# A dense six-expert layer beside an FFN, turned into a resident FFN and 37 gathered blocks for the two chosen experts

## The diff under test

The FFN and the experts become two stages.

In the first, all FFN weights lie in SBUF as BF16 after one load, and 8 chunks of 512 tokens go through it. The router runs one chunk ahead. It ranks the tokens of each expert by a matmul with a triangle of ones, and scatters (token, probability) to a table in device memory, in rows of 128 slots. Normalized tokens are stored as BF16. FFN plus residual is stored to the output. Meanwhile the expert weights are cast to BF16 from device memory to device memory.

In the second stage there are 37 blocks of 256 slots, a fixed number that is enough for any spread of 8192 choices over six experts. Blocks are taken in turn from the front and the back of the list, with one weight buffer each; a block whose expert is that of the block before it on its side skips the load by an index that is out of bounds. A block gathers its tokens' rows, transposes them by DMA, runs the upper layer (256 columns), both a gelu and a silu pass, one of which has a scale of zero, the sum of the two on VectorE, the lower layer (512 columns), and adds its rows to the output by an indirect DMA with an add. The layout of the weights and the bias tables are prepared ahead by reshaping the inputs; the old functions are replaced as a whole.

```diff
+NB = 37
+NQ = 2 * NB
+SEQ = [t // 2 if t % 2 == 0 else NB - 1 - (t - 1) // 2 for t in range(NB)]
...
+            def up(c):
+                xo = xt0(c)
+                for f in range(NF):
+                    n = NF * c + f
+                    if c == 0:
+                        for gi, (f0, _) in enumerate(W1G):
+                            if f0 == f:
+                                t.wait_ge(d_w1[gi], 16)
+                    if f == 0:
+                        if c == 0:
+                            t.wait_ge(a_pe, 4)
+                        else:
+                            t.wait_ge(d_xt, 64 * c)
+                            t.wait_ge(v_he, 4 * min(c + 1, NCH))
+                            if c == 1:
+                                t.wait_ge(v_y, 6)
+                    if n >= 3:
+                        t.wait_ge(a_h, n - 2)
+                    if c == 1 and f == 4:
+                        logits(1)
+                    if c == 1 and f == 14:
+                        ranks(1)
+                    if c == NCH - 1 and f == 26:
+                        table()
+                    for k in range(KD):
+                        mm = t.matmul(UPB[n % 3][:, :],
+                                      big[:, O_W1 + f * 1024 + k * 128:O_W1 + f * 1024 + (k + 1) * 128],
+                                      big[:, xo + k * 512:xo + (k + 1) * 512], start=(k == 0), stop=(k == KD - 1))
+                    mm.then_inc(s_up, 1)
...
+            def down_first():
+                router_h(0, 0)
+                router_h(0, 1)
+                for f in range(NF):
+                    if f == 3:
+                        router_h(0, 2)
+                        router_h(0, 3)
+                    if f == 17:
+                        logits(0)
+                    if f == 24:
+                        ranks(0)
+                    if f == 27:
+                        router_h(1, 0)
+                        router_h(1, 1)
+                    for gi, (f0, _) in enumerate(W2G):
+                        if f0 == f:
+                            t.wait_ge(d_w2[gi], 16)
+                    if f == 0:
+                        t.wait_ge(a_h, NF)
+                    for i in range(3):
+                        for h in range(2):
+                            mm = down_mm(2 * i + h, i, h, f)
+                            if f == NF - 1:
+                                mm.then_inc(s_dn, 1)
...
+            def down(c):
+                r = c + 1
+                for j in range(8):
+                    if r < NCH:
+                        if j == 0:
+                            router_h(r, 0)
+                            router_h(r, 1)
+                        if j == 1:
+                            router_h(r, 2)
+                            router_h(r, 3)
+                        if j == 5:
+                            logits(r)
+                        if j == 7:
+                            ranks(r)
+                    hn = 8 * c + j
+                    if j == 0:
+                        t.wait_ge(a_h, NF * (c + 1))
+                    t.wait_ge(v_y, dn_free(hn))
+                    for f in range(NF):
+                        mm = down_mm(hn, j // 2, j % 2, f)
+                    mm.then_inc(s_dn, 1)
+            def e_upper(b):
+                w = E_W1[b % 2]
+                x0 = E_XT[b % 2]
+                t.wait_ge(g_w1[b % 2], 16 * (b // 2 + 1))
+                t.wait_ge(g_xt[b % 2], 32 * (b // 2 + 1))
+                for q in range(6):
+                    if b:
+                        t.wait_ge(a_p2, 6 * (b - 1) + q + 1)
+                    elif q == 0:
+                        t.wait_ge(a_h, NF * NCH)
+                    elif q == 3:
+                        t.wait_ge(v_y, 63)
+                    elif q == 4:
+                        t.wait_ge(v_y, 64)
+                    elif q == 5:
+                        t.wait_ge(v_tb, 2)
+                    for j in range(2):
+                        f = 2 * q + j
                         for k in range(KD):
+                            mm = t.matmul(EB[q][:, j * 256:(j + 1) * 256],
+                                          big[:, w + f * 1024 + k * 128:w + f * 1024 + (k + 1) * 128],
+                                          big[:, x0 + k * 256:x0 + (k + 1) * 256], start=(k == 0), stop=(k == KD - 1))
+                    mm.then_inc(e_up, 1)
+            def e_down(b):
+                w = E_W2[b % 2]
+                h0 = E_G[b % 2]
+                t.wait_ge(g_w2[b % 2], 16 * (b // 2 + 1))
+                for j in range(4):
+                    i, h = j // 2, j % 2
+                    m = 4 * b + j
+                    if m >= 2:
+                        t.wait_ge(v_o, m - 1)
+                    for f in range(FE):
+                        if j == 0 and f % 4 == 0:
+                            t.wait_ge(v_hs, 3 * b + f // 4 + 1)
+                        mm = t.matmul(ED[h][:, :], big[:, h0 + f * 256 + i * 128:h0 + f * 256 + (i + 1) * 128],
+                                      big[:, w + f * 1024 + h * 512:w + f * 1024 + (h + 1) * 512],
+                                      start=(f == 0), stop=(f == FE - 1))
+                    mm.then_inc(e_dn, 1)
...
+            up(0)
+            down_first()
+            for c in range(1, NCH):
+                up(c)
+                down(c)
+            e_upper(0)
+            for b in range(1, NB):
+                e_upper(b)
+                e_down(b - 1)
+            e_down(NB - 1)
...
+            def e_pass(b, gelu, last):
+                pv = prmv[b % 3]
+                col = 0 if gelu else 1
+                dst = E_G[b % 2] if gelu else E_S[b % 2]
+                for q in range(6):
+                    if not last:
+                        a.wait_ge(e_up, 6 * b + q + 1)
+                        if q % 2 == 0 and b >= 2:
+                            a.wait_ge(v_hs, 3 * (b - 2) + q // 2 + 1)
+                    if gelu and b >= 2 and q == 0:
+                        a.wait_ge(e_dn, 4 * (b - 1))
+                    for j in range(2):
+                        f = 2 * q + j
+                        bo = (b % 2) * 24 + col * 12 + f
+                        mm = a.activation(big[:, dst + f * 256:dst + (f + 1) * 256], EB[q][:, j * 256:(j + 1) * 256],
+                                          AF.Gelu if gelu else AF.Silu, bias=bb[:, bo:bo + 1],
+                                          scale=pv[:, col:col + 1])
+                    mm.then_inc(a_p2 if last else a_p1, 1)
...
+            def e_out(b, j):
+                i, h = j // 2, j % 2
+                q = 2 * b + i
+                v.wait_ge(e_dn, 4 * b + j + 1)
+                v.wait_ge(v_b2, q + 1)
+                o = obv(q)[:, h * 512:(h + 1) * 512]
+                v.scalar_tensor_tensor(o, ED[h][:, :], pS[:, q:q + 1], o, op0=ALU.mult, op1=ALU.add).then_inc(v_o, 1)
...
+            def e_add(b, j):
+                v.wait_ge(a_p1, 6 * b + 2 * j + 2)
+                v.wait_ge(a_p2, 6 * b + 2 * j + 2)
+                g0 = E_G[b % 2] + j * 1024
+                s0 = E_S[b % 2] + j * 1024
+                v.tensor_add(big[:, g0:g0 + 1024], big[:, g0:g0 + 1024], big[:, s0:s0 + 1024]).then_inc(v_hs, 1)
...
+            def turn_xg(b):
+                sp.wait_ge(g_xg[b % 2], 32 * (b // 2 + 1))
+                if b >= 2:
+                    sp.wait_ge(e_up, 6 * (b - 1))
+                else:
+                    sp.wait_ge(s_up, NF * NCH)
+                dst = big[:, E_XT[b % 2]:E_XT[b % 2] + 2048].rearrange("p (k s) -> p k s", k=KD)
+                for i in range(2):
+                    o = (b % 2) * 2048 + i * 1024
+                    sp.dma_start_transpose(dst[:, :, i * 128:(i + 1) * 128],
+                                           r1buf[:, o:o + 1024]).then_inc(g_xt[b % 2], 16)
...
+            def scatter_slots(r):
+                g.wait_ge(v_sl, r + 1)
+                if r == 0:
+                    g.wait_ge(d_ti, 16)
+                for k in range(2):
+                    for i in range(4):
+                        o = (r % 2) * 16 + (k * 4 + i) * 2
+                        s = (r % 2) * 8 + k * 4 + i
+                        g.indirect_dma_start(tabA[:, :], bass.IndirectOffsetOnAxis(ap=sli[:, s:s + 1], axis=0),
+                                             rec[:, o:o + 2], None).then_inc(d_tb[r % 2], 16)
...
+            def cast_piece(n):
+                tab, rest = n % 2, n // 2
+                x, half = rest // 2, rest % 2
+                src, dst = (dE1, ws1) if tab == 0 else (dE2, ws2)
+                cs = slice(half * 6144, (half + 1) * 6144)
+                rows = slice(x * 128, (x + 1) * 128)
+                g.dma_start(dst[rows, cs].rearrange("p (a b) -> p a b", b=2048),
+                            src[rows, cs].rearrange("p (a b) -> p a b", b=2048)).then_inc(d_ec, 16)
...
+            def get_w(dst, src, b, s, idx):
```

(252 more changed lines are left out.)

1230 lines of the change are left out of this document (593 added, 637 removed).

## The computation

```python
xn = layernorm(x)
h = gelu(layernorm(xn @ r1_w + r1_b) * ln_g + ln_b)
p = softmax((h @ r2_w + r2_b) / temp + route_bias)
top_v, top_i = top_k(p, 2)
probs = zeros_like(p).at[arange(n)[:, None], top_i].set(top_v)
hh = einsum('nd,edf->enf', xn, W1) + b1[:, None, :]          # 6 experts, f = 1536
act = where(even, gelu(hh), silu(hh))
eo = einsum('enf,efd->end', act, W2) + b2[:, None, :]
x = x + einsum('ne,end->nd', probs, eo) + relu(xn @ fW1 + fb1) @ fW2 + fb2
```

## Baseline

| | |
|---|---|
| median time (3 runs, 3235.04 to 3255.34) | 3240.58 us |
| the profiled execution's own time | 3241.66 us |
| its span on the slowest core (cores 3216.6 to 3240.1) | 3240.1 us |
| TensorE busy (PE) | 3010.7 us, 93% |
| ScalarE busy (ACT) | 792.1 us, 24% |
| VectorE busy (DVE) | 561.8 us, 17% |
| GpSimd busy (POOL) | 38.6 us, 1% |
| moved by DMA | 540.43 MB, mean 167 GB/s |
| chain that ended last | PE 76%, DMA 14%, SyncE's sequencer 5% |

### One profiled run, no edit

One profiled execution on the slowest core, in us unless ns is written; L12 is line 12 of the kernel. 1 busy time (PEld: TensorE's weight loads), 2 busy tenths in 40 slices (PEclk: granted clock), 3 DMA queues, 4 the chain that ended last, 5 costly groups with the idle time before them and its releaser, 6 DMA issues.

```text
span 3240.1 us, 35685 instructions; the slowest of 8 cores (3216.6 to 3240.1 us)
## 1 busy us (share of the span) xinstructions
PE 3010.7 (93%) x13653; PEld 1352.1 (42%) x13930; DVE 561.8 (17%) x879; ACT 792.1 (24%) x1243; POOL 38.6 (1%) x50
## 2 busy tenths in 40 slices
PE   1849979999889999999999999999999999999998
PEld 0313434444434444444444444444444444444444
DVE  0201121111211112211221112211122112211111
ACT  1311212312223222232223222232222322221121
POOL 0000000000000000000000000000000000000000
PEclk8869989999999999999999999999999999999999
DMA  7659999999965334452435425353344434343332
GB/s 160 134 110 179 191 179 200 250 217 230 200 209 189 146 153 162 174 193 114 185 160 198 153 104 204 131 194 143 128 163 173 169 117 184 158 172 130 156 156 104
DMA packets 131843, 540.43 MB, mean 167 GB/s; under 512 B 65391, under 2 KB 66648, under 8 KB 112480
## 3 DMA queue, kind: packets, MB, share of 16 engines
q10 hardware_dynamic: 19872, 354.55, 28.0%
q0 software_dynamic: 40480, 110.13, 18.6%
q1 hardware_dynamic: 71328, 73.45, 8.4%
HBM read 537.04 MB, written 71.30 MB: 188 GB/s over the span
## 4 chain that ended last, share of the span: by engine, by line
PE 76%; DMA 14%; SPq 5%; issue 2%; ACT 1%; DVE 1%; DVEq 0%; ACTq 0%; POOLq 0%
PE psCD L362 18%; PE psEF L362 18%; PE psB L337 12%; PE psA L337 12%; PE psH L337 12%; SPq L689 5%; DMA scr<-w1buf 4%; DMA w1buf<-aW 4%; DMA w1buf<-scr 2%; PE psG L272 1%; DMA oac<-x 1%; DMA w2buf<-fW 1%; DMA w1buf<-fW 1%; SPq L698 1%; DMA y<-oac 1%
## 5 line engine op out<-in xcount | busy, mean ns | idle before, releaser
L362 PE MATMUL psCD<-w2buf,H_sb 128*128 128x512 bf16 x3264 | 744.1, 381 | 9.3 <-DVE oac L656 3.0
L362 PE MATMUL psEF<-w2buf,H_sb 128*128 128x512 bf16 x3251 | 739.1, 379 | 4.4 <-issue 0.5
L337 PE MATMUL psH<-xnT,w1buf 128*128 128x512 bf16 x2130 | 519.3, 384 | 48.4 <-DMA w1buf<-aW 26.9
L337 PE MATMUL psB<-xnT,w1buf 128*128 128x512 bf16 x2124 | 513.9, 382 | 21.9 <-DMA w1buf<-scr 13.6
L337 PE MATMUL psA<-xnT,w1buf 128*128 128x512 bf16 x2130 | 513.9, 381 | 12.3 <-ACT H_sb L475 4.4
L362 PEld LDWEIGHTS psCD<-w2buf,H_sb 128*128 128x128 bf16 x3328 | 325.3, 98 | 404.9 <-issue 18.6
L362 PEld LDWEIGHTS psEF<-w2buf,H_sb 128*128 128x128 bf16 x3328 | 324.3, 98 | 395.7 <-issue 6.8
L337 PEld LDWEIGHTS psH<-xnT,w1buf 128*128 128x128 bf16 x2168 | 212.2, 99 | 309.2 <-issue 63.1
L337 PEld LDWEIGHTS psB<-xnT,w1buf 128*128 128x128 bf16 x2168 | 211.7, 98 | 278.5 <-issue 29.9
L656 DVE SCALAR_TENSOR_TENSOR oac<-psCD,prS,oac 128x1024 f32<-128x1024 f32 x96 | 123.3, 1284 | 1175.6 <-PE psCD L362 1121.9
L337 PEld LDWEIGHTS psA<-xnT,w1buf 128*128 128x128 bf16 x2176 | 212.8, 98 | 271.1 <-issue 21.7
(11 more groups left out here) (100 smaller groups left out, 592.1 us busy)
## 6 DMA issues: line engine op xcount, KB each, us to landing
w1buf<-scr ACTq DMA_DIRECT2D x36, 3072.0 KB, 10.5
w2buf<-scr ACTq DMA_DIRECT2D x36, 3072.0 KB, 17.8
w1buf<-scr ACTq DMA_DIRECT2D x28, 2048.0 KB, 7.7
w2buf<-scr ACTq DMA_DIRECT2D x24, 2048.0 KB, 12.5
w2buf<-aW POOLq DMA_DIRECT2D x12, 3072.0 KB, 41.7
w1buf<-aW POOLq DMA_DIRECT2D x6, 3072.0 KB, 23.6
scr<-w1buf POOLq DMA_DIRECT2D x6, 3072.0 KB, 26.0
scr<-w2buf SPq DMA_DIRECT2D x6, 3072.0 KB, 17.0
```

Source lines behind the costliest of these rows:

```text
L337: mm = t.matmul(bk[:, :], src[:, k * fw + f * 128:k * fw + (f + 1) * 128], xnT[:, xo + k * CT:xo + (k + 1) * CT], start=(k == 0), stop=(k ...
L362: mm = t.matmul(bank[:, h * 512:(h + 1) * 512], H_sb[:, f * CT + i * 128:f * CT + (i + 1) * 128], w2buf[:, w2o + f * D + h * 512:w2o + f * ...
```

## On the chip

The edit saved 35.8% of the run time.

The changed kernel takes 2083.7 us (median of 9 runs, 2074.43 to 2111.63) against 3245.57 us for the kernel before beside it. The ratio is 0.6424, with a 95% interval of 0.6405 to 0.6442: 36% faster. The profiled execution has a span of 2087.8 us on its slowest core, core 3; the eight cores lie between 2044.3 and 2087.8 us.

A forecast was written before the change was run, and what follows sets the result against it. TensorE, busy for 93% of the span, was taken as the bound. Its remaining matmuls, 1709 us, plus 25 before the first matmul, 60 for weight load, 30 for passage and last rows and 100 for waits made about 1925 us, range 1830 to 2120.

The forecast's parts named there:

- The price of the matmuls: Experts' blocks: 96 matmuls of 256 columns at half price and 48 of 512 columns, 20.8 us a block, 768 us for 37.
- short waits: Whole kernel: one allowance of 100 us, shared with a lower clock at the start and 256-column matmuls that don't reach half.
- the first load: First stage: loading 16 MB of resident weights takes about 126 us, partly hidden by the first chunk's 125 us of matmuls; 60 us added.
- matmuls of FFN, router and blocks: TensorE's sum of 1709 us: FFN 886 us, router 55 us, 37 blocks 768 us.
- before the FFN's first matmul: Start of the kernel: about 25 us pass before the first matmul.
- passage and last added rows: Passage between the two stages and the last rows added to the output: 30 us together.
- The nearest limit: Blocks: DMA transposes, 16 squares at 1.234 us of issue, take 19.7 us of a 20.8 us block on one queue.
- the serial added rows: Blocks: if these or the transposes set the pace, a block takes 25 us and the kernel about 2080 us.
- ScalarE stays hidden in the blocks: Blocks: 24 activations of 256 columns take under 16.5 us, even at the 0.687 us of 512 columns.

## Review

### Why the prediction was right, and which sizes it missed

**The main cause.** Each token now goes through two experts in place of six. TensorE's busy time fell from 3010.7 to 1778.0 us, and the experts' part of the span from about 1993 us, matmuls alone, to 897.9 us with its waits; all the rest, every wait of the kernel before included, gained only 57 us. With 25 blocks in place of 37 the kernel took 1778.1 us, 25.5 us less for each block left out, with twelve of the fourteen loads of expert weights kept. So it is the number of blocks that sets the time of the experts' stage; weights that stay and bytes saved gave, with the new waits taken off, no more than those 57 us.

**The price of the matmuls was right.** The prediction put a block at 20.8 us of matmuls, with 256 columns at half the time of 512. Undisturbed blocks take 10.48 + 10.36 = 20.84 us. The Trainium skill's page "TensorE: Matmul & The Clock Gate", under "Wait — 56ns, not 53.3ns?", states N / 2.4 GHz plus about 2.5 ns from one matmul to the next at the upper clock. By that an estimate for 256 columns is 109.2 ns. The trace agrees: 10.48 us for 96 is 109.2 ns.

**The result lies in the range, 159 us above the predicted 1925 us.** The sizes of two allowances were wrong, that for short waits and that for the first load. In the profiled execution of 2087.8 us:

| term | predicted us | measured us |
|---|---|---|
| matmuls of FFN, router and blocks | 1709 | 1712 |
| before the FFN's first matmul | 25 | 26.5 |
| waits up to the second lower layer (first load) | 60 | 126.6 |
| waits in the later chunks | in the next line | 95.7 |
| waits in the blocks | 100 with the line above | 100.6 |
| passage and last added rows | 30 | 26.3, the last added rows alone |

(Waits are the stretch less its matmuls, at 1.73 us for eight or 20.84 us a block: 333.0 - 26.5 - 179.9; 1189.9 - 333.0 - 761.2; 2061.5 - 1189.9 - 771.0. The lower clock after a stop is in them.)

**The step that failed: "A lower clock at the start, short waits and matmuls of 256 columns that don't reach half get 100 us."** The waits of the later chunks and of the blocks took 196 us; the narrow matmuls, at 109.2 ns each, cost some 3 us, which stand in the first line of the table. They are no sum of many short waits but few long stops of TensorE, six of up to 18.9 us ahead of the later chunks' upper layers and fourteen of up to 12.1 us ahead of the blocks' lower layers, with a lower clock after them, and nearly all of one kind: a small transfer on the path lands late beside a large one, and engines that work in program order hand the delay on to TensorE. In the first stage the next chunk's input landed in 24 to 31 us beside a cast of expert weights; with only one expert's weights cast, in one chunk and not six experts' in six, the later chunks came down from 130 to 141 us to 120 to 124 us and the kernel to 1996 us. In the second stage an add or a parameter gather took 13 to 19 us in place of 7 and 5.5 us while new weights loaded; with no new weights loaded the stage took 793 to 799 us over the eight cores in place of 868 to 898 us, and the kernel 1958 to 1964 us. With the parameters gathered one block earlier, and all reloads kept, the stage took 800 to 810 us and the kernel 1982 us: the late landing costs most of its time only because the gather is asked for so late, behind two added rows in one queue. In the first stage no other order of ScalarE's program was tried, so there only the large transfers' half of the cause is shown.

Moving the casts from the upper to the lower layer did not help (2110 us): the inputs landed sooner, and the router's transposes, which then stood beside the casts, took up to 34.0 us in place of 4.5 us at most. The Trainium skill's page "DMA: Bandwidth & Descriptors", under "Issuing engines are not separate DMA queues", says that transfers started by the scalar, sync or gpsimd engine run on the same 16 DMA engines and interleave. The trace agrees: beside casts from GpSimd's queue, inputs from SyncE's took 24 to 31 us and transposes from SyncE's up to 34.0 us.

**The first load was undersized, 60 us for 126.6 us.** While the FFN's weights load, three inputs of the second chunk stand in the chain with 12.5, 24.8 and 23.6 us, one after the other, and then a transpose with 21.4 us. TensorE did not wait for the weights themselves: its idle time ahead of the upper layers of the first two chunks ended with ScalarE and VectorE. The rows are of the chain, and of the groups of the first 347 us.

```profile
39.40 12.47 DMA xin<-x
57.92 24.82 DMA xin<-x
87.68 23.62 DMA xin<-x
114.74 21.41 DMA big<-xn
```
```profile
L300 PE MATMUL ps<-big 128*128 128x512 bf16 x512 | 129.2, 419 | 90.6 <-ACT big L472 80.5 <-DVE yb L578 8.9 <-ACT big L442 1.3
```

This is read from the trace; no run tested it by itself, so the cause of these 126.6 us stays argued.

**The nearest limit was named wrongly.** The prediction took the transposes by DMA for what comes closest to a block's 20.8 us, with 16 squares of 1.234 us. A block issues two transposes of 128 by 1024, and each takes a median of 1.31 us, the time of one square before. So 2.6 us a block, not 19.7. Beside it the prediction named the serial added rows as the other way to blocks of 25 us and about 2080 us. The adds are part of the ring that was found, and the mean block was 24 us. That the total came so near, at 2083.7 us, is luck: the blocks gave only 100.6 us of the waits, and the first stage, which that forecast did not have, the rest. That ScalarE stays hidden in the blocks was right: 24 activations at 0.574 us are 13.8 us of a block, below its bound of 16.5 us, and TensorE waited 3.6 us for it over the whole stage.

### What to carry to other kernels

Price the matmuls that remain, then ask of each small transfer on the path what large one can be in flight beside it: here that was 13 to 34 us in place of 3 to 7. Such a delay costs nothing while the engines that wait for it have something else to do, so fetch parameters one block further ahead, which took the experts' stage from 868 to 898 us to 800 to 810 us here. By the same reading a wait for the next chunk's data should not stand ahead of the present chunk's activations; no run tried that. Moving a bulk transfer to another phase only helps if no small transfer on the path is there: moved to the lower layer, the casts made the kernel 1.6% slower.

### What the hardware showed that was not expected

A transpose by DMA of 128 by 1024 BF16 numbers costs its issuing queue about as much (median 1.31 us) as one of 128 by 128 (1.234 us), and lands in a median of 3.2 us. This is the row of the changed kernel's second stage, line 955, with minimum, median and maximum in ns.

```profile
L955 SPq DMA_TRANSPOSE big<-r1buf x70: 1217/1312/10485, 1207.5 to 2013.3; - x70
```

A stop costs TensorE more than the stop: its granted clock was 1.00 over an undisturbed stretch of blocks, and 0.91 over one with stops. The first stage is the same code in the changed kernel and in the three with an edit of the second stage alone (25 blocks, parameters earlier, no new weights). Yet it took 1176 to 1206 us on the eight cores of the changed kernel and 1132 to 1174 us on those of the three, and why stays open. A difference of that size in the whole time should not be given to an edit of the second stage.
